# A routed gated expert layer and an fp8 layer: loop's end reordered, unread products on TensorE, output finished three groups behind

## The diff under test

- The finish of a group comes three groups behind its rounding instead of two.
- At the loop's end, job 18's z is transposed inside the down product of job 17 (between its hi parts and its lo part), ScalarE's copy zT_hi of it waits for the hi parts to be read instead of for y, and VectorE's operations of jobs 18 and 19 are reordered.
- The diagonal matrix that VectorE made of the partition maxima, multiplied with ones, is replaced by the maxima themselves, broadcast, multiplied with the identity.
- TensorE runs 14, 12 and 3 products of 512 columns, which nobody reads, around the product that spreads the maximum and the first transposes.
- ScalarE's first scaling waits for x_inv and no longer for out_scale.

```diff
--- before.py
+++ after.py
@@ -70,7 +70,6 @@
         above = sb("above", [P, P], F16)
         ones_h = sb("ones_h", [P, P], F16)
         ones_bf = sb("ones_bf", [P, P], BF16)
-        ones_f = sb("ones_f", [P, P], F32)
         scale_coef = sb("scale_coef", [P, 4], F32)
         scale_off = sb("scale_off", [P, 4], F32)
         iota_q = sb("iota_q", [P, P], F16)
@@ -120,7 +119,6 @@
         job_inv_a = sb("job_inv_a", [P, JOBS], F32)
         job_z_mul = sb("job_z_mul", [P, JOBS], F32)
         job_mul = sb("job_mul", [P, JOBS], F32)
-        diag = sb("diag", [P, P], F32)
         wf_max = sb("wf_max", [P, 4], F32)
         wf_scale = sb("wf_scale", [P, 1], F32)
         wf_inv = sb("wf_inv", [P, 1], F32)
@@ -204,6 +202,7 @@
         a_done, az_done, silu_done, z_done, zT_done = sem("a_done"), sem("az_done"), sem("silu_done"), sem("z_done"), sem("zT_done")
         zT_hi_done, zT_lo_done, y_done, x1_done = sem("zT_hi_done"), sem("zT_lo_done"), sem("y_done"), sem("x1_done")
         h2_done, rmax_done = sem("h2_done"), sem("rmax_done")
+        last_hi_read = sem("last_hi_read")
         wfv_done, wfa_done, wfm_done, wft_done, wfq_done = (sem("wfv_done"), sem("wfa_done"), sem("wfm_done"),
                                                             sem("wft_done"), sem("wfq_done"))
         xm_step, xmax_done = sem("xm_step"), sem("xmax_done")
@@ -334,8 +333,7 @@
                 pool.memset(scale_coef[:, n:n + 1], float(coef))
                 ins = pool.memset(scale_off[:, n:n + 1], float(off * ONE))
             ins.then_inc(pool_const, 1)
-            pool.memset(ones_f[:, :], 1.0).then_inc(pool_const, 1)
-            pool.wait_ge(pool_const, 12)
+            pool.wait_ge(pool_const, 11)
             pool.tensor_copy(ident_bf[:, :], ident[:, :]).then_inc(pool_const, 1)
             pool.tensor_scalar(minus_ident[:, :], ident[:, :], -1.0, None, ALU.mult).then_inc(pool_const, 1)
 
@@ -450,7 +448,7 @@
                     mm = pe.transpose(hT_ps[:, k * P:(k + 1) * P], h[:, k * P:(k + 1) * P], ident[:, :])
                 mm.then_inc(hT_done, 1)
 
-            def product(ps, lhs_hi, lhs_lo, expert, lo_ready, first=None):
+            def product(ps, lhs_hi, lhs_lo, expert, lo_ready, first=None, hi_read=None):
 
 
                 for k in range(K):
@@ -466,8 +464,12 @@
                         pe.wait_ge(w_lo_done, K * first + k + 1)
                     mm = pe.matmul(ps, lhs_hi(k), w_block(w_lo, expert, k), start=False,
                                    stop=(first is not None and k == K - 1))
+                if hi_read is not None:
+                    mm.then_inc(last_hi_read, 1)
                 if first is None:
                     lo_ready()
+                    if hi_read is not None:
+                        hi_read()
                     for k in range(K):
                         mm = pe.matmul(ps, lhs_lo(k), w_block(w_hi, expert, k), start=False, stop=(k == K - 1))
                 return mm
@@ -492,7 +494,8 @@
                 if not isinstance(j, int) or j > 0:
                     pe.wait_ge(x1_done, j)
                 product(y_ps[:, :], lambda k: zT_hi[:, k * P:(k + 1) * P], lambda k: zT_lo[:, k * P:(k + 1) * P],
-                        expert, lambda: pe.wait_ge(zT_lo_done, j + 1)).then_inc(y_done, 1)
+                        expert, lambda: pe.wait_ge(zT_lo_done, j + 1),
+                        hi_read=(lambda: transpose_z(JOBS - 1)) if j == JOBS - 2 else None).then_inc(y_done, 1)
 
             def transpose_z(j):
                 pe.wait_ge(z_done, j + 1)
@@ -523,7 +526,8 @@
                     down(j - 1, expert_before)
                 if not isinstance(j, int) or j + 1 < JOBS:
                     next_tile, next_expert = tile_of(j + 1), expert_of(j + 1)
-                transpose_z(j)
+                if j < JOBS - 1:
+                    transpose_z(j)
                 if not isinstance(j, int) or j + 1 < JOBS:
                     up(j + 1, next_tile, next_expert)
 
@@ -536,16 +540,25 @@
             up(0, first_tile, first_expert)
             for j in range(WF_ONES + 1):
                 job(j)
-            pe.wait_ge(pool_const, 12)
-            pe.wait_ge(wf_step, 4)
-            pe.matmul(m_ps[:, 0:P], ones_f[:, :], diag[:, :], start=True, stop=True).then_inc(wf_max_done, 1)
+            pe.wait_ge(wf_step, 3)
+            pe.matmul(m_ps[:, 0:P], wf_max[:, 2:3].to_broadcast([P, P]), ident[:, :], start=True, stop=True)\
+                .then_inc(wf_max_done, 1)
             for j in range(WF_ONES + 1, JOBS):
                 job(j)
             down(JOBS - 1, expert_of(JOBS - 1))
 
-
-            pe.wait_ge(xm_step, 2)
-            pe.matmul(m_ps[:, P:2 * P], ones_f[:, :], diag[:, :], start=True, stop=True).then_inc(xmax_done, 1)
+            def keep_warm(n):
+
+                for _ in range(n):
+                    pe.matmul(hT_ps[:, :], ident_bf[:, :], wf_q[:, 0:D], start=True, stop=True)
+
+
+            pe.wait_ge(pool_const, 13)
+            pe.wait_ge(wfq_done, K)
+            keep_warm(14)
+            pe.wait_ge(xm_step, 1)
+            pe.matmul(m_ps[:, P:2 * P], xmax[:, 0:1].to_broadcast([P, P]), ident[:, :], start=True, stop=True)\
+                .then_inc(xmax_done, 1)
 
             def q_block(i, k):
                 return q_ps[:, i % 4 * D + k * P:i % 4 * D + (k + 1) * P]
@@ -570,9 +583,9 @@
                                        start=(k == 0), stop=(k == K - 1))
                 mm.then_inc(qT_done, 1)
 
-            pe.wait_ge(pool_const, 14)
-            pe.wait_ge(wfq_done, K)
+            keep_warm(12)
             transposed(0)
+            keep_warm(3)
             for g in range(GROUPS):
                 if g + 1 < GROUPS:
                     transposed(g + 1)
@@ -643,7 +656,9 @@
 
             def zT_high(j):
                 act.wait_ge(zT_done, j + 1)
-                if not isinstance(j, int) or j > 0:
+                if j == JOBS - 1:
+                    act.wait_ge(last_hi_read, 1)
+                elif j > 0:
                     act.wait_ge(y_done, j)
                 act.activation(zT_hi[:, :], zT_ps[:, :], ACT.Copy).then_inc(zT_hi_done, 1)
 
@@ -712,12 +727,14 @@
 
             def to_bf16(g):
                 act.wait_ge(f_done, g + 1)
+                if g == 0:
+                    act.wait_ge(xm_step, 4)
                 if reused(g, NB):
                     act.wait_ge(out_done, reused(g, NB))
                 act.activation(ring(y8, g, NB), ring(four_ps[:, :].rearrange("p (b d) -> p b d", d=D), g, 4),
                                ACT.Copy, scale=out_scale[:, :]).then_inc(y8_done, 1)
 
-            act.wait_ge(xm_step, 5)
+            act.wait_ge(xm_step, 3)
             V_AHEAD, Y_BEHIND = 4, 1
             for g in range(V_AHEAD):
                 scaled(g)
@@ -921,8 +938,6 @@
             def wf_spread():
                 dve.wait_ge(wf_step, 2)
                 dve.tensor_tensor(wf_max[:, 2:3], wf_max[:, 0:1], wf_max[:, 1:2], ALU.max).then_inc(wf_step, 1)
-                dve.wait_ge(wf_step, 3)
-                dve.tensor_scalar(diag[:, :], ident[:, :], wf_max[:, 2:3], None, ALU.mult).then_inc(wf_step, 1)
 
             def wf_scaling():
                 dve.wait_ge(wf_max_done, 1)
@@ -964,7 +979,7 @@
                 if fixed and j == TILES + E:
                     for n, op in enumerate([ALU.max, ALU.min]):
                         dve.tensor_reduce(ends[:, n:n + 1], block_of(x1, TILES - 1), AX.X, op).then_inc(rmax_done, 1)
-                if not fixed or j > E:
+                if E < j and j != JOBS:
                     shift_second(j - E - 1)
                 if new:
                     var_first(new[0])
@@ -973,8 +988,10 @@
                 if fixed and 1 <= j and j + 1 < E:
                     w_scaling(j + 1)
                     w_low(j + 1, [0])
-                if not fixed or j > E + 1:
+                if E + 1 < j and j != JOBS:
                     max_second(j - E - 2)
+                if j == JOBS - 1:
+                    max_second(j - E - 1)
                 if j + 1 < BY_DMA:
                     hT_low(j + 1)
                 if fixed and j == 0:
@@ -988,11 +1005,15 @@
                     result_table(j + 1)
                 if not fixed or 1 <= j <= JOBS:
                     add_y(j - 1)
+                if j == JOBS - 1:
+                    zT_low(j)
+                if j == JOBS:
+                    shift_second(j - E - 1)
                 if E - 1 <= j and new:
                     shift_first(new[0])
                 if not fixed or E <= j < TILES + E:
                     stats_second(j - E)
-                if not fixed or j < JOBS:
+                if j < JOBS - 1:
                     zT_low(j)
                 if not fixed or E <= j < TILES + E:
                     var_second(j - E)
@@ -1035,11 +1056,9 @@
                 .then_inc(rmax_done, 1)
             dve.wait_ge(rmax_done, TILES + 2)
```

(6 more changed lines are left out.)

## The program it belongs to

```python
# x: (4, 512, 512) f32, ids (4, 512), ctx: (4, 512, 512) f32 used as Wg, Wu and Wd, weight: (512, 512) bf16
def _L0_xattn_ref(hidden_states, token_ids, Wg, Wu, Wd):      # E = 4 experts
    expert_ids = jnp.minimum(clip(token_ids) // tokens_per_expert, E - 1)
    for e in range(E):
        g = jax.nn.silu(jnp.einsum('bsd,fd->bsf', hidden_states, Wg[e]))
        u = jnp.einsum('bsd,fd->bsf', hidden_states, Wu[e])
        y = jnp.einsum('bsf,df->bsd', g * u, Wd[e])
        out = jnp.where((expert_ids == e)[..., None], y, out)
    return out

def _L0_ffn_ref(x, weight):
    w_fp8, w_scale = _quant_e4m3(weight)      # scale = max|t| / 448 over the whole tensor
    x_fp8, x_scale = _quant_e4m3(x2d)
    return _scaled_mm(x_fp8, w_fp8.T, x_scale, w_scale)      # (acc * (sa * sb)) as bf16

x = x + jnp.tanh(g_xattn[0]) * _L0_xattn_ref(_layernorm(x), itok, ctx, ctx, ctx)
x = x + jnp.tanh(g_ffn[0]) * _L0_ffn_ref(_layernorm(x), weight)
```

## Where the time went without the edit

| | |
|---|---|
| median of 3 runs | 200.79 us |
| the profiled execution | 200.62 us |
| its span | 198.9 us |
| busy in the span | PE 76%, DVE 77%, ACT 57%, POOL 42% |
| 166 to 175 us | PE 7.64, DVE 8.40, ACT 7.16, POOL 4.12 us busy of 9.00 |
| 149 to 152 us | PE 0.00, DVE 2.77, ACT 0.81, POOL 0.55 us busy of 3.00 |

### One profiled run, no edit

How to read it: one execution, slowest core, us unless ns; L and a number is a source line. 1 busy time by engine, 2 the same in 40 slices (tenths; PEclk the granted TensorE clock), 3 DMA queues, 4 the chain that set the end, 5 groups by cost and what they waited for, 6 DMA issues and landing times.

```text
span 198.9 us, 3160 instructions
## 1 busy us (share of the span) xinstructions
PE 150.5 (76%) x775; PEld 76.2 (38%) x775; DVE 153.5 (77%) x351; ACT 112.6 (57%) x166; POOL 82.6 (42%) x118
## 2 busy tenths in 40 slices
PE   0151949999999798999998999999950297988700
PEld 0110424443555343544443445555420165654200
DVE  2876797798758799899989788766687876997820
ACT  2366596887524854588878543333322959666610
POOL 8258788321312344322486674011111014566770
PEclk9999996999999999999999999999998559999995
DMA  0937997200000222112212210000000001223351
GB/s 6 365 110 196 393 406 246 78 2 0 0 3 0 54 56 53 26 26 56 54 26 53 52 30 0 3 0 2 0 5 0 0 0 53 105 110 158 158 207 59
DMA packets 15440, 15.68 MB, mean 79 GB/s; under 512 B 10816, under 2 KB 11328, under 8 KB 15424
## 3 DMA queue, kind: packets, MB, share of 16 engines
q1 hardware_dynamic: 12576, 7.09, 11.8%
q0 software_dynamic: 2560, 8.39, 11.6%
q10 hardware_dynamic: 288, 0.00, 0.1%
HBM read 8.92 MB, written 4.19 MB: 66 GB/s over the span
## 4 chain that ended last, share of the span: by engine, by line
PE 43%; DVE 28%; issue 10%; POOL 7%; ACT 7%; DMA 1%; DVEq 1%; POOLq 0%
PE four_ps L467 10%; PE four_ps L459 9%; PE four_ps L472 9%; PE four_ps L584 4%; POOL x L343 3%; PE four_ps L500 3%; DVE bn L894 2%; DVE zT_lo L880 2%; PE q_ps L564 2%; DVE bn L846 2%; DVE w_hi L1058 2%; ACT y L717 2%; DVE z L875 2%; DVE w_lo L838 2%; POOL out L366 1%
## 5 line engine op out<-in xcount | busy, mean ns | idle before, releaser
L366 POOL DMA_INDIRECT out<-x,token_of x16 | 19.6, 1225 | 24.3 <-DVE x L1069 21.6
L361 POOL TENSOR_TENSOR rstd<-var,minus_half 128x1 f32<-128x1 f32 x16 | 8.8, 551 | 49.3 <-DVE var L902 49.3
L648 ACT ACTIVATE zT_hi<-four_ps 128x512 f16<-128x512 f32 x19 | 11.3, 595 | 19.0 <-PE four_ps L500 19.0
L459 PE MATMUL four_ps<-w_hi,hT_hi 128*128 x76 | 21.1, 391 | 0.8 <-ACT w_hi L611 0.7
L639 ACT ACTIVATE sg<-four_ps,job_inv_a 128x512 f32<-128x512 f32 x19 | 12.9, 678 | 15.4 <-PE four_ps L472 12.4
L467 PE MATMUL four_ps<-w_lo,hT_hi 128*128 x76 | 20.3, 392 | 0.0
L343 POOL DMA_INDIRECT x<-in_x,token_of x16 | 17.4, 1087 | 7.0 <-issue 4.2
L459 PE MATMUL four_ps<-w_hi,zT_hi 128*128 x76 | 19.5, 380 | 0.8 <-ACT zT_hi L648 0.8
L630 ACT ACTIVATE w<-x,nmr,rstd 128x512 f32<-128x512 f32 x16 | 13.0, 810 | 11.9 <-DVE nmr L908 11.5
L472 PE MATMUL four_ps<-w_hi,zT_lo 128*128 x76 | 19.5, 379 | 0.0
L467 PE MATMUL four_ps<-w_lo,zT_hi 128*128 x76 | 19.5, 379 | 0.0
(11 more groups left out here) (147 smaller groups left out, 306.0 us busy)
## 6 DMA issues: line engine op xcount, KB each, us to landing
w<-in_ctx_t SPq DMA_DIRECT2D x4, 1024.0 KB, 9.4
wf<-in_wf_t SPq DMA_DIRECT2D x1, 512.0 KB, 14.8
x<-in_x,token_of POOLq DMA_INDIRECT x16, 5.5
out<-x,token_of POOLq DMA_INDIRECT x16, 3.1
hT_hi<-h_row SPq DMA_TRANSPOSE x9, 2.3
hT_lo<-h_row SPq DMA_TRANSPOSE x9, 2.3
ids_s<-in_ids SPq DMA_DIRECT2D x1, 8.0 KB, 2.9
g_s<-in_g_x ACTq DMA_DIRECT2D x1, 0.5 KB, 2.7
```

Of the source, the lines that this page charges most:

```text
L366: pool.indirect_dma_start(out, bass.IndirectOffsetOnAxis(ap=token_of[:, i:i + 1], axis=0), block_of(x1, i), None, bounds_check=T - 1).then ...
L459: pe.matmul(ps, lhs_hi(k), w_block(w_hi, expert, k), start=(k == 0), stop=False)
```

## Timing with the edit

Faster: a run takes 1.7% less time than it did.

The changed kernel takes 197.24 us (median of 4 runs, 197.19 to 197.44) against 200.81 us for the kernel before, measured beside it (4 runs, 200.54 to 201.94). The ratio is 0.9827, with a 95% interval of 0.9806 to 0.9848: 3.6 us faster, about twice what was forecast. The profiled execution took 197.25 us, its span is 195.5 us (198.9 before), so the two traces show 3.4 of the 3.6 us.

A forecast was written before the change was run, and what follows sets the result against it. From the loop's end to the stores, the serial scale chain, VectorE in the final product's pipeline and GpSimd's stores set the time. The last store, near 191.3 instead of 193.09 us, gave -1.8 us: 199.0 us, range 197.6 to 200.3.

The forecast's parts named there:

- VectorE's lead: Final product's pipeline: one more group of distance removes nearly all 4.7 us of waits for y; last finish about 4 us sooner.
- What the scatters take back: Output's end: six stores follow group 6's later finish, at 0.97 to 1.43 us each; last starts near 191.3 instead of 193.09.
- The clock: Scale chain: unread products keep TensorE's clock near 1 instead of 0.50, bringing the third group's shifted operands about 1.7 us ahead.
- The start of the pipeline: Final product's pipeline: net of loop's end, diagonal and small operations, it starts about 0.3 us earlier.
- The reordered loop's end: Loop's end: transposes (0.60 us) inside job 17's product bring zT_hi sooner but delay y; a loss of 0.2 us.
- the diagonal and one small operation: Row maximum to spreading product: removing the diagonal saves 0.3 us, and ScalarE starts one small operation sooner.
- The strongest way to the other side: Stores slowed to 1.6 us each and pushed back a group, later add paid in full: 201.3 us; slower given 0.06.

## Looking back

### Why the prediction had the direction right and the size wrong

The forecast was 199.0 us, with a range of 197.6 to 200.3 us; the kernel takes 197.24 us instead of 200.81 us. The main cause of the gain is that VectorE finishes each group three groups behind its rounding and no longer stands still for y. With two groups' distance put back alone the kernel took 199.41 us (+2.2). The second cause is the full clock at the start of the second layer: with the unread products taken out alone it took 198.62 us (+1.4). With both taken back it took 200.84 us (+3.6), the time of the kernel before. The +1.4 is the less certain: the four runs behind it lie between +0.3 and +1.8.

**VectorE's lead: the step that failed.** The forecast let VectorE's last finish end about 4 us sooner, at 186 us instead of 190.3. It ended at 184.31 us, 5.9 us sooner. The waits for y, 4.7 us in all in the kernel before, were 0.0 in the changed one, and VectorE's pipeline began 0.5 us sooner: these two alone make 5.2 us. The forecast's own figures, 4.7 us of waits nearly all removed and a start 0.3 us earlier, already make 5.0, so the term was smaller than its own rows. Most of the remaining 0.7 us belong to the same waits: an operation of VectorE's that need not wait starts 0.08 us before the one ahead ends, and each of the seven waits took this overlap away too (0.6 us). The lead missing from the forecast, 1.6 us, is the whole of its miss in the traces: the last scatter was to start 1.8 us sooner and started 3.35 us sooner.

The waits were also not the distance's alone to remove, as the forecast had it. With the unread products taken out, three groups' distance left 1.6 us of them; at full clock with two groups' distance 4.0 us were left. Only both together brought them to 0.0.

**What the scatters take back: right.** Some 2.5 us (the lead of 4.3 us, 186 instead of 190.3, less the 1.8 us of the sum) were to be lost because six scatters follow group 6's finish. The last scatter started 3.35 us sooner while the last finish ended 5.93 us sooner, so 2.6 us were lost. In seven of eight kernels the last scatter started 8.0 to 8.3 us after group 6's finish ended, in the eighth 8.7 us, where two of the six scatters took longer (1.64 and 1.47 us against 1.48 and 0.97). A middle scatter left out changed nothing (197.56 us): the queue held about one scatter's backlog there. The end is therefore moved by what brings group 6's finish forward, and by the six scatters behind it, and not by the length of the queue before it.

**The clock: right.** The third group's shifted operands were to come 1.7 us ahead. TensorE's f32 transposes of them ended 2.28 us sooner, of which 0.53 us is the earlier start, so 1.75 us; and they come 1.75 us ahead with two groups' distance as with three, and not at all where the unread products are left out. (VectorE's work on the next group also came 1.7 us ahead, but by the distance: it did so at half clock too.) TensorE did nothing but the spreading product between 147.5 and 156.8 us in the kernel before, and its granted clock was 0.50 (1.2 GHz) from 153 until about 163 us; with the unread products it stayed at 1.00 (2.4 GHz), and eight f32 transposes took 1.11 us instead of 2.02. The Trainium skill, "TensorE: Matmul & The Clock Gate", section "Why this matters for your kernels", asks to leave no long idle gap between bursts of matmuls if the clock is to stay up; the two traces agree, with 0.50 and 1.00. A further part of what the unread products are worth was not in the forecast. The spreading product, which stands on the serial chain, took 0.77 us where they were left out and 0.49 us in the changed kernel. In the profiled execution of the kernel before it also took 0.49 us, as the clock there fell only after it, so this part is not in the 3.4 us between the two traces.

**The start of the pipeline: the sum was off, by terms on both sides.** The forecast was 0.3 us sooner; it was 0.53 us.
- The reordered loop's end was put down as a loss of 0.2 us. It cost 0.49 us in the traces, from z to the last product, and the kernel with the old loop's end took 196.87 us, 0.4 us less than the changed one. The reason given was the right one: the transposes inside job 17's product delay its y, and the single y_ps keeps the last product waiting for the addition, so that the earlier zT_hi is worth nothing.
- The serial chain from the last addition to ScalarE's first scaling took 5.63 us instead of 6.01, 0.4 us less, as forecast for the diagonal and one small operation (0.3 us and a little). No run took this part back alone.
- The diagonal was removed twice, and only the one on the second layer's chain was counted. The other, 0.29 us of VectorE in the loop's job 6, stood on the path too: silu to silu from job 7 to job 8 is 6.52 us without it and 6.84 us with it, and with it alone put back the kernel took 197.75 us (+0.5, of which the traces explain 0.3).
- A further 0.31 us of lead were there by job 2 already. In the kernel before, the granted clock was 0.83 between 30 and 40 us and in the changed one 1.00; but the changed kernel with one scatter less had such a dip at the same place (job 2's silu at 42.05 us). So about 0.2 us of this part are the dip of one execution and not the change.

**The strongest way to the other side.** It was that scatters slowed by a busier VectorE to 1.6 us each use up the lead, giving 201.3 us. In the changed kernel five scatters took 1.58 to 1.62 us, but all of them were among the first six; the last five, all begun after VectorE's last finish had ended, took 0.97 us each. The later addition was paid (0.5 us), but VectorE's lead was 1.6 us larger than the forecast had it.

### What to carry to other kernels

When an in-order engine finishes old groups between the steps of new ones, read its waits for the old group's result: the distance gives most of them back (4.8 us became 1.6 at half clock), while a faster producer alone leaves most of them (4.0 us with the full clock and two groups' distance); here it took both to remove them all. Each wait costs a little more than its row says, as the overlap with the operation ahead is lost too. Before such a change, find the finish after which the output queue never runs dry again, and ask what moves that one. An operation moved into an idle slot of TensorE is only free if the product that it splits frees nothing that the next step waits for.

### What the runs showed of the hardware

- The spreading product with a single f32 column broadcast as the stationary operand takes 0.30 us of weight load and 0.49 us in all, the same as with the full matrix of the kernel before (0.30 and 0.49 us), both at full clock. The diagonal bought nothing.
- How long TensorE's clock stayed up after its last dense product differed between three executions of three kernels: in the kernel before the mean was 1.00 from 151 to 152 us and 0.50 from 153 us on, in the changed kernel without unread products 0.50 from 151 us, and in the one with neither part 0.50 from 150 us, though in all three TensorE had stopped at about 147 us. The spreading product hit full or half clock accordingly (0.49, 0.77 and 0.76 us).
- Unread products around the gap do not always hold the clock: with all 29 of them and the old loop's end the granted clock was 0.71 between 158 and 163 us in the one profiled execution, and 1.00 in those of the changed kernel and of the one with two groups' distance.
- A scatter of 128 rows of 2 KB occupies GpSimd for 0.97 us plus 0.30 us of gap where VectorE is done, and mostly about 1.6 us beside VectorE's work in the changed kernel (up to 1.94 us in the one with two groups' distance), though some beside it took 0.97 us too. The Trainium skill, "SBUF — State Buffer", section "Who interferes with whom", says that GpSimd and VectorE share one pair of ports and that GpSimd's building of DMA descriptors can be held up by a VectorE operation; the longer scatters agree with that, but no run here tells which of VectorE's operations does it.
